# Six maxima instead of nine ahead of the first score block, without dummy products

## The edit

`CARRY` goes from 9 to 6, so that 14 instead of 17 maxima stand ahead of the first score block; the other three are handed out beside score blocks, two to a block. The stretch loses its dummy products: one behind each of its 18 entries (17 maxima, one transposition) and four at its end, 22 products of 512 columns.

```diff
-CARRY = 9
+CARRY = 6
...
             pe.wait_ge(k_ones, 16 * SHIFTS)
             pe.wait_ge(v_ones_set, 2)
             pe.wait_ge(v_copied, NT)
-            for entry in STREAM[1]:
-                stream([entry])
-                keep_warm(1, BU_BANK)
-            keep_warm(4, BU_BANK)
+            stream(STREAM[1])
             for n in range(NQ):
                 pe.wait_ge(shift_dma, 16 * SHIFTS * (n + 1))
```

## What the kernel has to compute

```python
x_mod = _rms(x) * (1.0 + scale_msa[:, None, :]) + shift_msa[:, None, :]
q, k, v = jnp.split(x_mod @ qkv_w, 3, axis=-1)          # then 16 heads of 16
q = _rms(q, lnq_w); k = _rms(k, lnk_w)
q, k = _rope(q, k, pos)
scores = jnp.einsum('bhqd,bhkd->bhqk', q, k) / jnp.sqrt(jnp.float32(Dh))
attn = jax.nn.softmax(scores, axis=-1)
attn_out = jnp.einsum('bhqk,bhkd->bhqd', attn, v)
x = x + gate_msa[:, None, :] * (attn_out @ proj_w + proj_b)
h = _rms(x) * (1.0 + scale_mlp[:, None, :]) + shift_mlp[:, None, :]
x = x + gate_mlp[:, None, :] * (jax.nn.silu(h @ w1_w) * (h @ w3_w) @ w2_w)
```

## The kernel as it stood

| What | Value |
|---|---|
| two executions | 248.78 and 258.81 us |
| the profiled execution, its own time | 249.21 us |
| its span, slowest core (all cores: 243.7 to 247.4) | 247.4 us |
| mean granted TensorE clock of the cores | 0.931 to 0.951 |
| TensorE products busy | 218.8 us (88%), 1484 instructions |
| VectorE busy | 167.2 us (68%), 394 instructions |
| ScalarE busy | 115.8 us (47%) |
| the 64 maxima on VectorE | 41.7 us, mean 686 ns |
| all 98 dummy products on TensorE | 30.3 us, mean 427 ns |
| the 64 products for the maxima on TensorE | 25.5 us, mean 403 ns |

### One profiled run, no edit

How to read it: one execution, slowest core, us unless ns; L and a number is a source line. 1 busy time by engine, 2 the same in 40 slices (tenths; PEclk the granted TensorE clock), 3 DMA queues, 4 the chain that set the end, 5 groups by cost and what they waited for, 6 DMA issues and landing times.

```text
span 247.4 us, 3961 instructions; the slowest of 8 cores (243.7 to 247.4 us)
## 1 busy us (share of the span) xinstructions
PE 218.8 (88%) x1484; PEld 153.6 (62%) x1484; DVE 167.2 (68%) x394; ACT 115.8 (47%) x188; POOL 70.5 (28%) x107
## 2 busy tenths in 40 slices
PE   8469879977999999699898976889999989999994
PEld 3357758954999789669777542534344434445883
DVE  5858879478853689887699897699888870003112
ACT  5236318003872943663776361503665658951010
POOL 3530192076386504483215072105000000001000
PEclk9957988975999999889999999599999999999999
DMA  5999960000000000000000000090000000000001
GB/s 138 289 267 331 260 207 2 0 3 1 1 15 0 0 3 0 0 0 3 0 3 1 0 4 0 10 310 31 3 0 3 2 0 3 3 0 0 0 3 42
DMA packets 7123, 11.98 MB, mean 48 GB/s; under 512 B 1024, under 2 KB 4544, under 8 KB 7104
## 3 DMA queue, kind: packets, MB, share of 16 engines
q1 hardware_dynamic: 7104, 11.73, 16.2%
HBM read 11.38 MB, written 0.26 MB: 47 GB/s over the span
## 4 chain that ended last, share of the span: by engine, by line
PE 59%; DVE 25%; POOL 4%; issue 4%; DMA 3%; ACT 2%; SPq 1%; DVEq 0%; ACTq 0%; POOLq 0%
DVE pmax L1112 8%; PE P L1507 7%; PE P L1519 7%; PE P L1694 6%; PE P L1682 5%; PE P L1536 5%; PE P L1659 4%; PE P L1765 4%; PE P L1485 3%; PE P L1462 3%; PE P L1441 3%; PE P L1431 3%; DMA pos_i<-in_pos 3%; PE P L1773 2%; DVE xn L736 2%
## 5 line engine op out<-in xcount | busy, mean ns | idle before, releaser
L1112 DVE TENSOR_REDUCE pmax<-P 128x1 f32<-128x512 f32 x64 | 41.7, 686 | 4.7 <-PE P L1659 4.7
L1406 ACT ACTIVATE s_buf<-P 128x1024 f32<-128x1024 f32 x32 | 32.8, 1024 | 25.2 <-PE P L1682 24.6
L1441 PE MATMUL P<-ones_bf 128*128 128x512 bf16 x98 | 30.3, 427 | 1.3 <-DVE ones_bf L796 1.1
L1659 PE MATMUL P<-work,q_st 96*128 96x512 bf16 x64 | 25.5, 403 | 4.4 <-DVE pmax L1112 3.3
L1694 PE MATMUL P<-s_buf,v_all 128*32 128x256 f32 x256 | 20.2, 391 | 0.1
L527 POOL TENSOR_SCALAR nrm<-nrm 128x2 f32<-128x2 f32 x5 | 2.1, 417 | 61.1 <-DVE nrm L716 61.1
L1682 PE MATMUL P<-q_st,work 98*128 98x256 bf16 x128 | 19.4, 273 | 0.0
L1431 PE MATMUL P<-ident,xn 128*128 128x128 f32 x52 | 9.7, 308 | 10.8 <-DVE xn L736 7.7
L1519 PE MATMUL P<-w_hi,h_hi 128*128 128x256 f32 x64 | 19.2, 299 | 0.0
L1441 PEld LDWEIGHTS P<-ones_bf 128*128 128x128 bf16 x98 | 10.3, 109 | 13.7 <-issue 5.0
L1519 PE MATMUL P<-w_lo,h_hi 128*128 128x256 f32 x64 | 18.1, 283 | 0.0
(11 more groups left out here) (214 smaller groups left out, 470.3 us busy)
## 6 DMA issues: line engine op xcount, KB each, us to landing
v_all<-in_L_cond_W SPq DMA_DIRECT2D x2, 1024.0 KB, 17.5
work<-in_L_cond_adaln_w SPq DMA_DIRECT2D x1, 1536.0 KB, 23.8
s_buf<-in_L_cond_w_w SPq DMA_DIRECT2D x2, 704.0 KB, 7.5
x_tok<-in_x SPq DMA_DIRECT2D x1, 768.0 KB, 11.3
work<-in_L_cond_Wm SPq DMA_DIRECT2D x1, 768.0 KB, 14.7
w_qkv<-in_L_cond_qkv_w SPq DMA_DIRECT2D x1, 768.0 KB, 13.3
s_buf<-in_L_cond_w_w SPq DMA_DIRECT2D x1, 640.0 KB, 8.9
work<-in_L_cond_Wm SPq DMA_DIRECT2D x1, 512.0 KB, 6.7
```

Source lines behind the costliest of these rows:

```text
L1112: v.tensor_reduce(out=pmax[:, m, hd, t, half:half + 1], in_=bank, axis=AX.X, op=ALU.max).then_inc(bank_used, 1)
L1406: a.activation(probs[:, b % (PV_LAG + 1), :], (P01, P23)[b % 2][:, :], ACT.Exp).then_inc(p_ready, 1)
L1441: mm(bank, ones_bf[:, :], ones_bf[:, :].unsqueeze(1).to_broadcast([P, BANK // P, P]), start=True, stop=True)
L1659: return mm(bank, q_st[0:SP_ROWS, h, t * P:(t + 1) * P], k_st[0:SP_ROWS, h, half * BANK:(half + 1) * BANK], start=True, stop=True)
```

## On the chip

Slower: a run takes 1.8% more time than it did.

The kernel with the change took 254.01 us in the median of 11 executions (251.96 to 263.61), beside 249.22 us for the kernel before in 10 (247.52 to 259.96). The ratio is 1.018 with a 95% interval of 1.0143 to 1.0218: slower, clear of the noise, while the interval leaves open whether by more than 2%.

The account below looks back on a forecast made before the run. Two chains, VectorE's maxima and TensorE's dummies, run side by side before the first score block; behind it TensorE is the limit. Terms -1.2, +0.65 and +1.0 give about +0.5 us on 249: 249.5 us, range 247.2 to 254.0.

Parts of the forecast that it names:

- the last shift: End of the maxima beside the score blocks: no term of its own; only the three moved maxima were priced, 0.65 us.
- The price of a moved maximum: Beside the score blocks, where TensorE is the limit: 0.216 us lost for each maximum, 0.65 us for three.
- The earlier start: Ahead of the first score block: it starts when the shift's DMA lands, 0.5 to 1.5 us earlier; -1.2 us summed.
- the sum: Whole kernel: -1.2 us earlier start, +0.65 moved maxima, +1.0 clock, about +0.5 us on 249.
- The clock at the first score blocks: First score blocks without dummies: some 4 us at clock 0.50, 2 us lost in perhaps half the cores, +1.0 us.
- The rival named as strongest: First ten microseconds of score blocks: clock stays at 0.50, costing 5 us, 254.5 us; slower by over 2% got 0.06.

## Afterwards

### Why the prediction missed

The prediction was 249.5 us, no change that counts, with a range up to 254.0 and 0.92 on a change within 2%. Measured were 254.01 us and a ratio of 1.018, a slowdown clear of the noise. The time was lost in two places, told here by quads, the four groups of eight score blocks. The larger loss comes from the smaller carry, six instead of nine maxima of the next quad ahead of the first score block, and it lies at the end of the stream of maxima, in the third quad (2.5 us in the mean core of the profile). The other comes from the missing dummies, the products that nobody reads, and lies in the first quad (2.0 us). With the carry at six and a dummy still behind every entry, the kernel took 252.62 us beside 247.76, ratio 1.0196, as slow as the whole change; with the dummies left out alone it took 250.05 us, ratio 1.0101.

- **The step that failed: the last shift, a term put at nothing.** The prediction priced the three moved maxima at 0.65 us where TensorE is the limit, and took the rest of the score blocks as it was. But the plan hands out two maxima to a block, and six leaves an even number. The last two then share a block with the last shift (VectorE makes it from the last quad's maxima, TensorE transposes it). TensorE waits 1.69 us for VectorE there instead of 1.12, and in 6 of 8 cores the granted clock fell from 2.4 to 1.2 GHz behind that wait. The third quad went from 11.97 us to 13.34 without the fall and 14.8 or more with it. With seven, which leaves an odd number, and the dummies kept, the wait was 1.12 us, that quad took 12.45 us in every core, and the mean core was 0.1 us longer; with eight the wait was 1.69 us again and the mean core 1.6 us longer. In the changed kernel itself, seven instead of six brought that quad to 12.45 us and the mean core from 4.3 us to 1.9 us above the kernel before, but the time only to 251.44 us, ratio 1.0149: the slowest core gains less than the mean.
- **The price of a moved maximum** was right where the order stays: two moved maxima made the third quad 0.48 us longer (predicted 0.43).
- **The earlier start**, the gain from dropping the dummies ahead of the scores, was put at 1.2 us in the sum. The stretch ahead of the scores shrank by 0.44 us in the mean (10.6 to 11.8 us over the cores before, 10.0 to 11.8 after). The DMA of the first shift is what ends it: with the change the first score block came 2.6 to 4.3 us after its issue, in the kernel before, behind the dummies, 3.1 to 3.7. There was little to gain behind the dummies.
- **The clock at the first score blocks** was the right mechanism and too small: 1.0 us in the sum, as 2 us in half of the cores. It stood at half in all eight, for 3.5 to 6.8 us of the score blocks, and the first quad grew by 1.99 us in the mean. It was at half before the wait for the shift's DMA began: up to there TensorE was busy for 5.50 of 8.40 us in the slowest core, idle for about the third that was predicted. With the dummies left out alone that quad took 14.88 us instead of 12.52.
- **The rival named as strongest**, half clock through ten microseconds of score blocks, was not it. The clock came back sooner there, and fell a second time forty microseconds later. Its price was also added wrongly: 5 us in place of the 1.0 us already in the sum give 253.5 us, not 254.5.
- **Mean and slowest core.** The sum was one for a typical core; the time is that of the slowest of eight. A fall of the clock that strikes some cores can raise the slowest more than the mean: in the profiled execution with the smaller carry alone one core in eight lost the clock at the first score blocks too, and that one, at 251.8 us, set the time, the others ending at 246.0 to 248.4.

Two things stay open. The halves cost 3.5 and 1.9 us in the mean core and the whole 4.3 with a standard error of 0.4; by the ratios the dummies add nothing on top of the smaller carry (1.018 beside 1.0196). Why they add up to less was not shown. And the 1.1 us by which the cores of the profiled execution were early before the stretch were not explained.

The Trainium skill, TensorE: Matmul & The Clock Gate, section on HAM oscillation, describes work between waits for a DMA in which each wait lets the clock fall and the next work starts slow. In the changed kernel the order was another: in all eight cores the clock stood at half before the wait for the shift's DMA began (in the slowest from 162 us, the wait from 163.6). Three cores of kernels that kept the dummies do agree: they lost the clock behind waits for that DMA of 1.36 us (carry at six), 1.56 and 1.90 us (at seven). In the third quad the clock fell behind a wait for VectorE alone.

### What to carry to other kernels

When work is moved from one stage to a later one, follow it to its new end: what comes last there, and who waits for it. A plan that hands out items by twos changes with the parity of what is left, so try the neighbouring numbers before judging an amount. Price an idle TensorE twice, once for the wait and once for the clock behind it, and on eight cores count how many cores are struck, since the slowest one is the time.

### What the runs showed of the hardware that was not expected

- The stall of 1.69 us of TensorE ahead of the last shift, at full clock, was followed by half clock in 16 of 20 undisturbed cores with the carry at six (three profiles), but in 1 of 6 with the carry at eight; behind the stall of 1.12 us it fell in none of 32 cores (four kernels). What makes the difference between six and eight is not settled. The wait for the first shift's DMA does not sort by its length either: with the carry at six and the dummies kept, one core lost the clock behind 1.36 us, and two kept it behind 1.46 and 1.48.
- At 1.2 GHz a score block with its values took 1.98 us, at 2.4 GHz 1.11 us.
- The shift's small DMA took 2.6 to 2.7 us from issue to the first score product in four cores of after and 3.5 to 4.3 in the other four. In core 0 (2.6) the share of busy DMA engines was down to 0.21 in 162 to 164 us, when it was issued; in core 5 (4.3) loads of weights issued earlier on the same queue still kept 0.92 of them busy in these two microseconds. The Trainium skill, DMA: Bandwidth & Descriptors, section on queues, rings and completion order, says that each DMA engine consumes the descriptors of a ring in order; the two cores agree with it.
